# z's scale in two steps and ahead of turned x's low parts, nine tiles from the first table, the plan in five parts, and a new order in the eighth batch of an attention and expert kernel

## The chip, the cores and the metric

The kernel runs on one core of one Trainium2 chip. The metric is device time in microseconds (us) from one launch, as the median of several runs. TensorE (PE in the profile; PEld is its weight load) does the matmuls and transposes, ScalarE (ACT) and VectorE (DVE) the elementwise work, GpSimd (POOL) small chains, some elementwise work and the indirect DMAs, and SyncE (SP) issues the other DMAs. The engines run side by side, each through its own instructions in order, and wait for each other on semaphores.

## The reference, cut to what matters

```python
# x: (8, 512, 256), ctx: (8, 512, 192); 4 heads of 64; 8 experts, hidden size 1024, 2 experts for each token
x = x + tanh(g_xattn) * attention(_layernorm(x), ctx)     # _layernorm: eps 1e-5, no scale or bias
def _ln(x, scale, bias):                                  # EPS = 1e-6
    m = mean(x); v = mean(square(x - m))
    return (x - m) * rsqrt(v + EPS) * scale + bias
# the expert part is given _layernorm(x), so z = _ln(_layernorm(x)) and two normalisations stand one in the other
logits = _ln(xf, router_ln_scale, router_ln_bias) @ router_w.T + router_b
topw, topi = top_k(softmax(logits), 2);  topw = topw / sum(topw)
h = gelu(_ln(xf, ls, lb) @ W1.T + B1);   y = h @ W2.T + B2     # for each expert
x = x + tanh(g_ffn) * sum over the two chosen experts of weight * y
```

## The kernel before, in words

The work has two stages.

**Attention, eight batches of 16 units.** A unit `u` is one head of 128 queries. In unit `u` TensorE turns the probabilities (`turn(u)`), makes the scores of unit `u + 2` and multiplies the probabilities of unit `u - 1` with the values (`weigh`). ScalarE makes the exponential of unit `u + 1`, which opens its unit, and copies the turned probabilities of unit `u`. VectorE takes the maximum for unit `u + 2` (`row_max`) and the low parts of the turned probabilities (in the eighth batch there are none: the products there are of float32). Between these lie the side steps, placed by tables: `UNIT_OF` says in which unit TensorE does a step, `AT` where the others do theirs. The side steps of batch `b` prepare the next batch (turned x: `xT0`, `xT1`; keys, queries and values: `k`, `q`, `v`) and finish the batch before (`oT`, `out`: attention's output and the residual; z's statistics and scale; `z_norm`; turned z: `zT`; `logits`, twelve routing steps, `prefix`: each token's place among an expert's rows). Every operand is held as a high and a low float16 part.

GpSimd works through one list in each batch: the low parts of the context, the residual (`residual`, L690), `w1_scale` twice, the low parts of turned x (`turned_low`, L736), the scale of z (`scale_of_z`, L699 to L707), `w1_low` twice, the low parts of turned z, the scale of the next x (L678 to L681), and eight indirect DMAs that scatter the rows of two batches before into each expert's region (`scatter`, L728). `link` counts a semaphore up and waits for it between two steps that depend on each other. TensorE's step `q0` waits for the low parts of `xT1`; ScalarE's `z_norm` in units 7 and 8 waits for z's scale.

**Experts, 36 tiles of 256 rows.** A tile is a product with w1 (`hidden`), a gelu on ScalarE, high and low parts, a product with w2 (`back`), and an indirect DMA that adds the rows. TensorE runs `hidden(j + 1)`, turns the rows of tile `j + 2` (`rows_turn`, L1178) and then `back(j)`. Which expert and which rows a tile has stands in tables that VectorE computes (`plan`). The first table holds `EARLY_TILES` tiles; it is made in the eighth batch from the counts of the batches before. The other tables need all counts and are made in tiles 3 to 5: `plan_mixed`, `plan_halves`, `plan_late`. The rows of the first tile from a later table (`more_rows(EARLY_TILES - 2)` on SyncE) need `tables` at 3, the pad rows stored behind each region, and the last batch's scatter. In the tiles of `SCALAR_HIGH` ScalarE makes the high part of the hidden values, elsewhere VectorE. `PAIRS` tiles hold two halves of different experts.

In the eighth batch w2's pieces 2 to 13 are also split: `w2_high` on ScalarE (L897) and `w2_low` on VectorE (L1547), by the tables `LAST_W2_HIGH` and `LAST_W2_LOW`; pieces 0 and 1 are split in the first batch (`FIRST_W2`). `ROUTE` places the twelve routing steps.

## Time and profile before

| | us |
|---|---|
| median of 3 runs | 765.27 |
| the three runs | 764.75, 765.27, 769.51 |
| profiled execution, its own time | 769.73 |
| its span, first to last instruction | 768.0 |
| TensorE busy | 711.1 |
| VectorE busy | 595.5 |
| ScalarE busy | 448.3 |
| GpSimd busy | 369.6 |
| mean granted TensorE clock | 0.974 |

The profiled execution has 1.7 us outside its span. The expert stage runs from about 352 us to the end, so the attention batches fill a little under half of the span. Its time is that of the slowest of the three runs, 4.5 us over the median.

### The profile page before, as it was taken

What the parts mean: (1) busy time and instruction counts of PE and PEld (TensorE: products, weight loads), DVE (VectorE), ACT (ScalarE), POOL (GpSimd) and SP (SyncE); (2) the same over time, 40 slices, a digit from 0 to 9 for tenths busy, and PEclk for the clock granted to TensorE, in tenths of its full rate; (3) what the DMA queues carried; (4) which work ended last, traced back from release to release, by engine and by line L of the source; (5) the groups of instructions that cost most, each with busy time, mean ns of one, the idle gap of its engine ahead of it and who ended that gap; (6) DMA issues with size and microseconds to landing.
All of it is one profiled execution on the core that took longest, in us unless ns stands there. A gap on an engine that the chain in (4) does not pass through costs nothing.

```text
span 768.0 us, 22695 instructions
## 1 busy us (share of the span) xinstructions
PE 711.1 (93%) x7218; PEld 597.3 (78%) x7219; DVE 595.5 (78%) x1431; ACT 448.3 (58%) x905; POOL 369.6 (48%) x337
## 2 busy tenths in 40 slices
PE   8798989898989897888999899998999999999995
PEld 6566776767676766787888788998998899989984
DVE  6787999889898988877578877767777677777763
ACT  3687889888888886777665343344433333333321
POOL 3586547878888887434336332231330433223323
PEclk9898999999999999988999999999999999999998
DMA  8653444645454545564336422454227423222313
GB/s 230 199 144 98 111 132 123 176 124 174 122 176 114 157 106 184 187 194 162 81 54 183 73 51 48 97 140 125 44 50 254 69 42 55 45 52 41 55 16 40
DMA packets 68720, 86.92 MB, mean 113 GB/s; under 512 B 7200, under 2 KB 61728, under 8 KB 68448
## 3 DMA queue, kind: packets, MB, share of 16 engines
q1 hardware_dynamic: 55120, 67.63, 30.4%
q0 software_dynamic: 13520, 18.23, 13.7%
q8 instruction: 49, 0.80, 0.4%
q14 instruction: 31, 0.25, 0.1%
HBM read 44.25 MB, written 29.00 MB: 95 GB/s over the span
## 4 chain that ended last, share of the span: by engine, by line
PE 52%; POOL 16%; DVE 10%; issue 9%; ACT 8%; DMA 2%; DVEq 1%; ACTq 0%; POOLq 0%; SPq 0%
PE psum L1051 47%; POOL expert_rows L728 4%; POOL stage L717 3%; PE psum L1134 2%; ACT arena L904 2%; PE psum L1178 1%; POOL arena L685 1%; DVE arena L1547 1%; PE psum L1074 1%; POOL arena L736 1%; ACT arena L922 1%; DVE late L1701 1%; DMA out<-v_y,y_idx 1%; DVE v_z L1672 1%; DVE neg_max L1647 1%
## 5 line engine op out<-in xcount | busy, mean ns | idle before, releaser
L980 ACT ACTIVATE late<-psum,b_s 128x256 f32<-128x256 f32 (+1 forms) x320 | 124.9, 450 | 139.3 <-PE psum L1051 139.2
L1051 PE MATMUL psum<-arena,late 128*128 x1728 | 194.6, 273 | 1.0 <-DVE late L1701 0.6
L1051 PE MATMUL psum<-v_z,w_hi 128*128 128x256 f16 (+1 forms) x1248 | 186.9, 262 | 4.2 <-DVE v_z L1681 3.9
L1051 PEld LDWEIGHTS psum<-arena,late 128*128 128x128 f16 x1728 | 168.7, 98 | 21.2 <-issue 1.8
L1051 PE MATMUL psum<-v_z,w_lo 128*128 128x256 f16 x496 | 135.5, 273 | 0.0
L1051 PEld LDWEIGHTS psum<-v_z,w_hi 128*128 x1248 | 116.6, 98 | 17.4 <-issue 6.0
L798 POOL DMA_INDIRECT acc_rows<-v_y,y_idx x36 | 58.0, 1611 | 132.9 <-DVE v_y L1727 108.7
L798 POOL DMA_INDIRECT out<-v_y,y_idx x34 | 54.1, 1591 | 125.6 <-DVE v_y L1727 85.2
L1701 DVE TENSOR_TENSOR late<-late 128x512 f16<-128x512 f32 x144 | 98.5, 692 | 6.2 <-ACT late L993 2.1
L904 ACT ACTIVATE arena<-psum,neg_max 128x512 f32<-128x512 f32 x128 | 88.2, 690 | 11.8 <-DVE neg_max L1647 11.8
L1647 DVE TENSOR_REDUCE neg_max<-psum 128x1 f32<-128x512 f32 x128 | 87.1, 681 | 10.1 <-PE psum L1051 9.0
L1134 PE MATMUL psum<-ident,arena 128*128 128x128 f32 x512 | 83.2, 286 | 12.1 <-ACT arena L904 10.6
L1512 DVE TENSOR_TENSOR arena<-psum,arena 128x512 f16<-128x512 f32 x112 | 76.6, 684 | 16.0 <-ACT arena L922 15.5
L922 ACT ACTIVATE arena<-psum 128x512 f16<-128x512 f32 (+1 forms) x128 | 77.1, 602 | 7.6 <-PE psum L1134 7.4
L1051 PE MATMUL psum<-arena 128*128 128x512 f16 x256 | 78.9, 392 | 0.2 <-DMA arena<-arena 0.2
L908 ACT ACTIVATE v_z<-v_z 128x512 f16<-128x512 f32 x35 | 22.0, 630 | 91.0 <-DVE v_z L1672 91.0
L1699 DVE CAST late<-late 128x512 f16<-128x512 f32 x116 | 49.7, 428 | 28.7 <-ACT late L980 24.4
L1134 PEld LDWEIGHTS psum<-ident,arena 128*128 128x128 f32 x512 | 57.3, 145 | 17.5 <-ACT arena L904 12.5
L1051 PEld LDWEIGHTS psum<-v_z,w_lo 128*128 x496 | 48.7, 98 | 5.8
L1672 DVE TENSOR_SCALAR v_z<-psum,els_s,elb_s 128x256 f32<-128x256 f32 (+1 forms) x80 | 37.3, 513 | 16.9 <-issue 15.3
L1051 PEld LDWEIGHTS psum<-v_y,arena 128*128 128x128 f16 (+1 forms) x704 | 42.6, 120 | 9.4 <-issue 2.2
L717 POOL TENSOR_SCALAR stage<-stage 128x1024 f32<-128x1024 f32 x16 | 44.2, 2775 | 3.7 <-DMA stage<-in_w1T 3.0
(245 smaller groups left out, 1190.2 us busy)
## 6 DMA issues: line engine op xcount, KB each, us to landing
arena<-arena SPq DMA_DIRECT2D x96, 128.0 KB, 2.4
rows_r<-expert_rows SPq DMA_DIRECT2D x32, 260.0 KB
stage<-in_w1T SPq DMA_DIRECT2D x16, 512.0 KB, 5.9
arena<-in_x SPq DMA_DIRECT2D x8, 512.0 KB, 4.3
late<-in_x SPq DMA_DIRECT2D x8, 512.0 KB, 4.9
late<-in_w2T SPq DMA_DIRECT2D x8, 512.0 KB, 5.4
acc_rows<-late SPq DMA_DIRECT2D x8, 512.0 KB, 3.0
stage<-in_w2T SPq DMA_DIRECT2D x8, 512.0 KB, 5.2
```

The source lines that it names most:

```text
L717: pool.tensor_scalar(stage[s][:, :], stage[s][:, :], W_SCALE, None, ALU.mult).then_inc(stage_scaled, 1)
L798: pool.indirect_dma_start(to, bass.IndirectOffsetOnAxis(ap=y_idx[par][:, s:s + 1], axis=0), y_out[par][:, s, :], None, compute_op=ALU.add) ...
L904: act.activation(prob[t], bank_s[t], ACT.Exp, bias=neg_max[:, t:t + 1]).then_inc(exp_done, 1)
L922: act.activation(pT[t] if final else pT_hi[t], bank_t[t], ACT.Copy).then_inc(pT_hi_done, 1)
L980: last = act.activation(hid[:, m, cols], bank_h[m][:, cols], ACT.Gelu, bias=b1_s[:, bass.ds(e * HC + 2 * m + i, 1)], scale=1.0 / W_SCALE)
L1051: last = pe.matmul(dst, a, b_, start=start and i == 0, stop=stop and i == len(pairs) - 1)
L1134: last = pe.transpose(bank_t[t][:, k * P:(k + 1) * P], prob[t][:, k * P:(k + 1) * P], ident[:, :])
L1512: v.tensor_tensor(pT_lo[t], bank_t[t], pT_hi[t], ALU.subtract).then_inc(pT_lo_done, 1)
L1647: v.tensor_reduce(neg_max[:, t:t + 1], bank_s[t], AX.X, ALU.max, negate=True).then_inc(max_done, 1)
L1672: last = v.tensor_scalar(z_aff[:, c, s * wide:(s + 1) * wide], bank[:, c * TILE + s * wide:c * TILE + (s + 1) * wide], els_s[:, col], elb_ ...
L1699: v.tensor_copy(h_hi[h][:, cols], hid[:, m, :]).then_inc(h_hi_done, 1)
L1701: v.tensor_tensor(h_lo[h][:, cols], hid[:, m, :], h_hi[h][:, cols], ALU.subtract).then_inc(h_lo_done, 1)
```

## The change

- **z's scale.** The two normalisations one in the other were two reciprocal roots, joined by seven linked steps. As var / (var + 1e-5) + 1e-6 over var + 1e-5 is one fraction, the whole scale is (var · (1 + 1e-6) + 1e-11) to the power -0.5, which is two linked steps. `scale_of_z(b - 1)` now stands ahead of the low parts of turned x in GpSimd's list.
- **First batch.** Pieces 0 and 1 of w2 are split in units 7 and 9 instead of 13 and 14; ScalarE's copies of w1's pieces go to units 5, 6, 11, 12 instead of 4, 5, 10, 11.
- **Eighth batch.** Pieces 8 to 10 of w2 are split two to three units earlier, the twelve routing steps end in unit 13, `prefix` is in unit 14 instead of 15, `gap` in unit 14 instead of 15, and `w2_low` of piece 13 comes behind the last `normalise`.
- **Experts.** Nine tiles instead of seven come from the first table and from `SCALAR_HIGH`; sixteen instead of eighteen are late ones, and the pairs are tiles 16 to 19 instead of 14 to 17. The plan is made in five parts, with a tile between each two.

```diff
-SCALAR_HIGH = range(7)
-EARLY_TILES, SINGLE_TILES = 7, 3
-LATE_TILES, MIXED_TILES, PAIRS = 18, 7, 4
+SCALAR_HIGH = range(9)
+EARLY_TILES, SINGLE_TILES = 9, 3
+LATE_TILES, MIXED_TILES, PAIRS = 16, 7, 4
...
-              "z_stats": (3, 3, 4, 4), "o_norm": (5, 9, 14), "w1_first": (4, 5, 10, 11)}
-        LAST_O_NORM = (5, 9, 13)
-        LAST_W2_HIGH = {0: (2,), 2: (3,), 3: (4,), 4: (5,), 5: (6,), 6: (7,), 11: (8,), 12: (9,), 13: (10,), 14: (11, 12)}
-        LAST_W2_LOW = {1: (2,), 3: (3,), 4: (4,), 5: (5,), 6: (6,), 7: (7,), 12: (8,), 13: (9,), 14: (10, 11)}
-        FIRST_W2 = {13: 0, 14: 1}
+              "z_stats": (3, 3, 4, 4), "o_norm": (5, 9, 14), "w1_first": (5, 6, 11, 12)}
+        LAST_O_NORM, LAST_GAP = (5, 9, 13), 14
+        LAST_W2_HIGH = {0: (2,), 2: (3,), 3: (4,), 4: (5,), 5: (6,), 6: (7,), 9: (8,), 10: (9,), 11: (10,), 14: (11, 12)}
+        LAST_W2_LOW = {1: (2,), 3: (3,), 4: (4,), 5: (5,), 6: (6,), 7: (7,), 10: (8,), 11: (9,), 12: (10,), 14: (11,)}
+        FIRST_W2 = {7: 0, 9: 1}
...
+        LAST_ROUTE = {(12, 3): (0, 1, 2, 3), (13, 0): (4, 5, 6, 7), (13, 1): (8, 9, 10, 11)}
+        LAST_UNIT = {"prefix": 14}
...
-            X_STEPS, Z_STEPS = 2, 7
+            X_STEPS, Z_STEPS = 2, 2
...
-                link(z_step, c + 1, pool.tensor_scalar(rs[:, 2, :], var, LN_EPS, None, ALU.add))
-                link(z_step, c + 2, pool.tensor_tensor(rs[:, 3, :], rs[:, 2, :], half[:, :], ALU.pow))
-                link(z_step, c + 3, pool.tensor_tensor(rs[:, 4, :], rs[:, 3, :], rs[:, 3, :], ALU.mult))
-                link(z_step, c + 4, pool.tensor_tensor(rs[:, 5, :], rs[:, 4, :], var, ALU.mult))
-                link(z_step, c + 5, pool.tensor_scalar(rs[:, 5, :], rs[:, 5, :], LN2_EPS, None, ALU.add))
-                link(z_step, c + 6, pool.tensor_tensor(rs[:, 6, :], rs[:, 5, :], half[:, :], ALU.pow))
-                link(z_step, c + 7, pool.tensor_tensor(rs[:, 7, :], rs[:, 3, :], rs[:, 6, :], ALU.mult))
+                link(z_step, c + 1, pool.tensor_scalar(rs[:, 2, :], var, 1.0 + LN2_EPS, LN_EPS * LN2_EPS, ALU.mult, ALU.add))
+                link(z_step, c + 2, pool.tensor_tensor(rs[:, 7, :], rs[:, 2, :], half[:, :], ALU.pow))
...
+                if b > 0:
+                    scale_of_z(b - 1)
                 for step in steps_of(b):
                     if step.kind == "xT":
                         turned_low(step)
-                if b > 0:
-                    scale_of_z(b - 1)
...
             normalise(B - 1, NT_TOK - 1, (B - 1) % 2)
+            w2_low(PROBS - 1)
...
             tile(3, 1)
             plan_mixed()
             tile(4, 0)
+            plan(FULL_TILES, HALVES_AT, gone[:, 0:1], TILE, big, big_weight)
+            v.wait_ge(tables, 3)
+            tile(5, 1)
             plan_halves()
-            tile(5, 1)
+            tile(6, 0)
+            plan(HALVES_AT, SLOTS, gone[:, 0:1], P, half_left, half_weight)
+            v.wait_ge(tables, 4)
+            tile(7, 1)
             plan_late()
-            tile(6, 0)
+            tile(8, 0)
```

**GpSimd, one middle batch.** `mv` are the statistics, `rs` the scales, `arena<-rows_r,arena` the low parts of turned x, `w_lo<-stage,w_hi` those of w1. Before:

```order
L717 TENSOR_SCALAR stage<-stage 128x1024 x2
L736 TENSOR_TENSOR arena<-rows_r,arena 128x512 x2
L699 TENSOR_TENSOR rs<-mv,minus 128x4
L700 TENSOR_SCALAR rs<-mv 128x4
L701 TENSOR_TENSOR rs<-rs,half 128x4
L702 TENSOR_TENSOR rs<-rs 128x4
L703 TENSOR_TENSOR rs<-rs,mv 128x4
L704 TENSOR_SCALAR rs<-rs 128x4
L705 TENSOR_TENSOR rs<-rs,half 128x4
L706 TENSOR_TENSOR rs<-rs 128x4
L707 TENSOR_TENSOR rs<-rs 128x4
L712 TENSOR_TENSOR w_lo<-stage,w_hi 128x1024 x2
```

Changed:

```order
L714 TENSOR_SCALAR stage<-stage 128x1024 x2
L701 TENSOR_TENSOR rs<-mv,minus 128x4
L702 TENSOR_SCALAR rs<-mv 128x4
L703 TENSOR_TENSOR rs<-rs,half 128x4
L704 TENSOR_TENSOR rs<-rs 128x4
L733 TENSOR_TENSOR arena<-rows_r,arena 128x512 x2
L709 TENSOR_TENSOR w_lo<-stage,w_hi 128x1024 x2
```

z's chain is 4 instructions instead of 9, and it went ahead of the two low parts of turned x, which `q0` waits for.

**VectorE, end of the eighth batch.** `logit`, `tmp`, `top` and `hots` are routing steps, `arena<-late,arena` and `arena<-stage,arena` are `w2_low`, `v_z` and `extras` belong to the first tile's rows, `place` to `slot_i` is `prefix`, `p_inv` and `late<-psum,p_inv` are `normalise`. Before, the last stretch:

```order
L1675 COPY extras<-rows_r 128x8
L1547 SCALAR_TENSOR_TENSOR arena<-late,arena 128x1024
L1681 TENSOR_TENSOR v_z<-v_z 128x512
L1547 SCALAR_TENSOR_TENSOR arena<-late,arena 128x1024
L1430 TENSOR_TENSOR place<-psum,base 128x32
L1433 TENSOR_TENSOR base<-psum,base 128x8
L1434 TENSOR_TENSOR placed<-hots,place 128x64
L1436 TENSOR_REDUCE slot_f<-placed 128x8
L1438 CAST slot_i<-slot_f 128x8
L1655 RECIPROCAL p_inv<-psum 128x4
L1657 TENSOR_TENSOR late<-psum,p_inv 128x256
```

Changed, the routing steps and `prefix`:

```order
L1398 TENSOR_REDUCE top<-tmp 128x4
L1400 TENSOR_TENSOR hots<-code,top 128x32
L1421 TENSOR_TENSOR hot<-hots 128x32
L1422 TENSOR_TENSOR top<-top 128x4
L1649 RECIPROCAL p_inv<-psum 128x4
L1651 TENSOR_TENSOR late<-psum,p_inv 128x256
L1545 SCALAR_TENSOR_TENSOR arena<-stage,arena 128x1024
L1429 TENSOR_TENSOR place<-psum,base 128x32
L1432 TENSOR_TENSOR base<-psum,base 128x8
L1433 TENSOR_TENSOR placed<-hots,place 128x64
L1435 TENSOR_REDUCE slot_f<-placed 128x8
L1437 CAST slot_i<-slot_f 128x8
```

Changed, the last stretch:

```order
L1669 COPY extras<-rows_r 128x8
L1545 SCALAR_TENSOR_TENSOR arena<-late,arena 128x1024
L1675 TENSOR_TENSOR v_z<-v_z 128x512
L1649 RECIPROCAL p_inv<-psum 128x4
L1651 TENSOR_TENSOR late<-psum,p_inv 128x256
L1545 SCALAR_TENSOR_TENSOR arena<-late,arena 128x1024
```

`prefix` went ahead of the first tile's rows, and the last `normalise` stands ahead of one `w2_low` that it stood behind.

**VectorE, behind tile 3.** `big_weight` is the last preparation of the mixed tiles' plan. Before:

```order
L1615 CAST big<-cnt_j 128x8
L1616 TENSOR_TENSOR big_weight<-gone_step,big 128x8
L1564 SCALAR_TENSOR_TENSOR cum<-one,big 128x8
L1565 TENSOR_TENSOR past<-tile_f,cum 128x56
L1567 TENSOR_TENSOR past_n<-past,big_weight 128x56
L1568 TENSOR_REDUCE tab<-past 128x7
```

Changed:

```order
L1613 CAST big<-cnt_j 128x8
L1614 TENSOR_TENSOR big_weight<-gone_step,big 128x8
L1695 TENSOR_TENSOR late<-late 128x512 x2
L390 TENSOR_LOAD tile_expert
L390 ISA x2
L1666 ISA
```

The plan proper (from `cum` on) no longer follows at once; the next tile's low parts and its rows come first.

## Rows read from the trace of the kernel before

**Rows 1.** Page, part 1: busy time of each engine.

```profile
PE 711.1 (93%) x7218; PEld 597.3 (78%) x7219; DVE 595.5 (78%) x1431; ACT 448.3 (58%) x905; POOL 369.6 (48%) x337
```

**Rows 2.** Busy time by stretch; then the granted clock, DMA share, GB/s.

```profile
640.00:680.00 40.00, 40.00 (x369) 36.00 (x367) 29.28 (x67) 13.41 (x30) 9.54 (x6) 1.00 0.29 50
```

**Rows 3.** TensorE in time order, end of the first batch.

```profile
67.23 0.84 PE L1051 MATMUL psum<-v_z,arena 128*128 128x65 f16 x12 [1.29 <-DVE arena L1512]
```

**Rows 4.** Busy time by stretch, start of the second batch.

```profile
68.00:70.00 2.00, 2.00 (x10) 1.47 (x9) 1.15 (x4) 1.78 (x3) 1.20 (x1) 0.50 0.61 217
...
70.00:72.00 2.00, 2.00 (x20) 1.94 (x19) 1.81 (x3) 0.60 (x1) 1.92 (x2) 0.50 0.00 0
```

**Rows 5.** Time order in the fourth batch around z's scale, engine by engine.

```profile
157.44 0.38 DVE L1352 BATCH_NORM_AGGREGATE mv<-stats 128x2 f32<-128x6 f32 x4 [0.16 <-DVE stats L1347]
...
157.62 2.26 POOL L736 TENSOR_TENSOR arena<-rows_r,arena 128x512 f16<-128x512 f32 x2
...
159.85 0.19 POOL L699 TENSOR_TENSOR rs<-mv,minus 128x4 f32<-128x4 f32 x1
...
161.74 0.20 POOL L702 TENSOR_TENSOR rs<-rs 128x4 f32<-128x4 f32 x1 [0.18 <-POOL rs L701]
...
161.52 1.46 PE L1051 MATMUL psum<-arena,wqo 128*128 128x512 f16 x6
...
164.75 1.09 ACT L867 ACTIVATE rows_b<-late,rs 128x256 f32<-128x256 f32 x2 [1.04 <-POOL rs L707]
```

**Rows 6.** ScalarE exponentials that open units 7 and 8, second and sixth batch.

```profile
85.30 0.68 ACT L904 ACTIVATE arena<-psum,neg_max 128x512 f32<-128x512 f32 x1
...
88.94 0.67 ACT L904 ACTIVATE arena<-psum,neg_max 128x512 f32<-128x512 f32 x1
...
238.66 0.68 ACT L904 ACTIVATE arena<-psum,neg_max 128x512 f32<-128x512 f32 x1
...
243.29 0.67 ACT L904 ACTIVATE arena<-psum,neg_max 128x512 f32<-128x512 f32 x1
```

**Rows 7.** Time order around z's scale in the eighth batch.

```profile
317.64 0.19 POOL L699 TENSOR_TENSOR rs<-mv,minus 128x4 f32<-128x4 f32 x1 [8.79 <-DVE mv L1352]
...
320.34 1.19 POOL L704 TENSOR_SCALAR rs<-rs 128x4 f32<-128x4 f32 x1 [0.20 <-POOL rs L703]
...
323.64 1.09 ACT L867 ACTIVATE rows_b<-late,rs 128x256 f32<-128x256 f32 x2 [2.02 <-POOL rs L707]
...
325.36 0.66 PE L1134 MATMUL psum<-ident,arena 128*128 128x128 f32 x4 [2.35 <-ACT arena L904]
```

**Rows 8.** TensorE and VectorE in time order, end of the eighth batch.

```profile
340.19 0.66 PE L1178 MATMUL psum<-ident,rows_r 128*128 128x128 f32 x4 [1.46 <-DVE late L1657]
...
342.19 0.17 PE L1051 MATMUL psum<-hot,before 128*128 128x8 f16 x1 [0.91 <-DVE hot L1422]
...
349.82 1.94 PE L1074 MATMUL psum<-ident,late 128*128 128x128 f32 x8 [3.13 <-DVE late L1657]
...
334.85 2.36 DVE L1547 SCALAR_TENSOR_TENSOR arena<-late,arena 128x1024 f16<-128x1024 f32 x1
...
337.57 0.19 DVE L1393 TENSOR_TENSOR tmp<-logit,top 128x32 f32<-128x32 f32 x1
...
340.05 1.22 DVE L1547 SCALAR_TENSOR_TENSOR arena<-late,arena 128x1024 f16<-128x1024 f32 x1
```

**Rows 9.** VectorE and TensorE where the seventh batch meets the eighth.

```profile
299.98 2.63 DVE L1438 CAST slot_i<-slot_f 128x8 int32<-128x8 f32 x1
...
303.90 0.63 PE L1074 MATMUL psum<-ident,late 128*128 128x128 f32 x4 [3.13 <-DVE late L1657]
```

**Rows 10.** TensorE and the transfer queue in the first expert tiles.

```profile
417.81 0.39 PE L1051 MATMUL psum<-v_z,w_hi 128*128 128x256 f16 x2 [0.48 <-DVE v_z L1681]
...
425.38 0.63 PE L1178 MATMUL psum<-ident,rows_r 128*128 128x128 f32 x4 [2.16 <-issue]
...
421.93 8.45 SPq L571 DMA_DIRECT2D rows_r<-expert_rows  x3
```

27 lines of the change are left out of this document (12 added, 15 removed).

## The prediction

> **What bounds the kernel now.** I read the page's busy times first: TensorE is busy 93% of the span [rows 1]. The busy times by stretch divide this: a stretch of the expert tiles is full at full clock [rows 2], so nothing but less TensorE work or a stall can move it. The attention batches are a ring of TensorE, ScalarE and VectorE, each nearly full, in which a wait of one is soon a wait of all. The stalls and the granted clock in time order then say where time can come from. There are five places: the end of the first batch [rows 3, 4], z's scale in the middle batches [rows 5, 6], the same in the eighth [rows 7], the eighth's end [rows 8], and the rows of the eighth tile [rows 10]. A sixth, at the meeting of batches seven and eight [rows 9], isn't touched, but matters for what the profiled execution stands for.
>
> **The base.** The profiled execution took 769.73 us, 4.5 over the median of 765.27. In it a cast of eight numbers on VectorE took 2.63 us, and TensorE then stood 3.13 us [rows 9], after which its clock was down for a while. That is about what separates the slowest run from the other two, so I take it as a thing that happens in some executions, and carry my sum from 769.73 over to the median as a difference.
>
> The Trainium skill (SBUF — State Buffer, "Who interferes with whom") says that VectorE and GpSimd share a port pair that one instruction holds to its end, while the other blocks fully. The long cast fits it [rows 9].
>
> **z's scale, middle batches.** Before, GpSimd does the low parts of turned x at 157.62 (2.26 us), then z's chain from 159.85; ScalarE waited 1.04 us for its end [rows 5]. The new chain is the old one up to its fourth instruction, with the last product in that place: that starts 1.89 after the first (161.74 - 159.85), so the chain takes some 2.05 instead of 4.8. But it stands first now and must wait for z's statistics, which end at 157.44 + 0.38 = 157.82; with 0.18 for the hand-over it runs 158.00 to 160.05, the low parts to 162.31, and `q0` on TensorE, which needs them, starts at 162.35 instead of 161.52 [rows 5]: 0.83 later, in each of six batches, since the same three distances repeat in them.
>
> What this costs depends on ScalarE. It waits for `q0`, copies it, and goes on to z's rows. From the exponential that opens unit 7 to that of unit 8 it takes 3.64 in the second batch, where z's scale was in time, and 4.63 in the sixth, where it wasn't [rows 6]; the units behind are equally long in both, so this goes one to one into the time. Changed, both become 3.64 + 0.83 = 4.47. Two batches lose 0.8 each, four gain some 0.2: **+0.8**. Bounds: 0 (the delay is taken up behind) to +2.
>
> **First batch.** Splitting two pieces of w2 in units 13 and 14 costs ScalarE and VectorE about 1 us each, and TensorE stands before the second batch, last 1.29 [rows 3]. Its clock then falls to 0.50 for 4 us in which it is busy throughout [rows 4]: 2.0 lost. In units 7 and 9 ScalarE has gaps of 0.9 while it waits for `q0` and `q1`, but VectorE's `w2_low` (1.22 in the row of [rows 8]) waits for the copy and holds up the next maxima. Following the three engines through units 4 to 15 in the new order, I get the twelfth unit 3 us late, and the second batch's start where it was, within 0.2. The gain is then the clock: **-2.0**, if TensorE's new short stalls in units 9 to 12 (I count four of about 1 us) don't bring the clock down there. If they do: 0.
>
> **Eighth batch, z's scale.** The old chain began at 317.64 and one of its steps was stretched to 1.19; ScalarE waited 2.02 for it, and TensorE stood 2.35 and ran slowly behind it [rows 7]. The new chain is done at 319.7, before ScalarE comes at 321.6, and no low parts of x stand here. So the exponential comes 2.0 earlier, and the slow stretch behind it (about 1.5) goes too.
>
> **Eighth batch, order.** The stalls before are 1.46, 0.91 and 3.13 [rows 8], the last because three things of VectorE stand ahead of the last `normalise`. Now ScalarE has two `w2_high` in units 9 and 10, where it also copies turned z, so TensorE waits for exponentials there (0.8 and 1.2), and eats what z's scale gave. GpSimd's residual (2.4 us) holds up one `w2_low`, as it did before, when it made it 2.36 instead of 1.22 [rows 8]; the routing behind it reaches its twelfth step (0.19 for one and about 0.22 with the hand-over) at 339.0 to 339.6. `prefix` is now ahead of `weigh(13)`, the first rows' turning, `turn(15)` and two more `weigh`, and TensorE has nothing left from 335.8 on: a new stall of **3.2 to 3.4**, and some 3 to 4 us at half clock behind it. The work behind it ends at 344.6 to 345.2, `normalise` follows at once (0.6), and the transposes of `oT0` start at 345.4 to 346.0 instead of 349.82 [rows 8]: 3.9 to 4.4 earlier. Before, those and the first products after them ran at half clock, 1.5 lost; now the stall ahead of them is short. Between -3.9 and -5.9 I take **-5.0**. A bound on the poor side is -2 (half of it lost to clock or to another late w2 piece).
>
> **Experts.** The rows of tile 7 were asked for at 421.93 and TensorE stood 2.16 for them; 0.48 more at 417.81 is for low parts that stood behind the plan [rows 10]. Now tile 7's rows come from the first table, and those of tile 9, the first that needs the pads, the scatter and the second table, are due two tiles, some 22 us, later. VectorE's longest block of planning goes from 29 linked steps to 18, at some 0.21 each from 6.1 to 3.8 us. Together **-2.7** (2.16 and 0.48). ScalarE takes the high parts of two more tiles, where it is half idle. Pairs and the copy of the accumulated rows to the output move by two tiles, at the same cost. Bounds: -1.5 (a later wait takes the place of half) to -3.5 (VectorE's earlier freedom saves something more).
>
> **Sum.** 0.8 - 2.0 - 5.0 - 2.7 = -8.9: 769.73 becomes 760.8, and the median **756.4**.
>
> **Rivals.**
> 1. *The clock still falls in the first batch.* Between units 9 and 12 TensorE would be idle about 4 us in 10, where before the fall it was idle a little more densely. For it: the nearness; against: no single stall over 1.2. It gives 756.4 + 2.0 = 758.4. Chance 0.2.
> 2. *The long cast in most runs.* Nothing in the change moves the cast against the residual it meets, so its chance should stay one to two in four. If the middle run has it: 756.4 + 4.5 = 760.9. By the port rule of the Trainium skill (SBUF — State Buffer, same section) it is settled by which of two instructions starts first, which a tenth of a microsecond may turn. Chance 0.17.
> 3. *The eighth batch gives little.* `prefix` waits longer, the clock stays down into the first tile: -2 instead of -5, so 759.4. Chance 0.13.
> 4. *Slower: the clock falls in every batch at `q0`.* The wait of 0.83 before `q0` is new in six batches. If it brings the clock down each time, each costs about 2.0 as in [rows 4]; six cost 12, and 756.4 + 12 = 768.4, slower by 0.4%; with up to four falls it would still be a gain. Against it: TensorE has other short waits in the middle batches now, and the full clock outlasts them. Chance 0.03.
> 5. *The change doesn't do what it says in the tiles*: the later table is needed as early as before. 756.4 + 2.7 = 759.1. Little speaks for it. Chance 0.03.
>
> **How the numbers follow.** The forecast as it stands, within about 2 either way, has 0.44. About 1% (7.7 us) is what a measurement of this kernel can tell from no change; the line for faster is 757.6. The likeliest case lies below it in most of its spread (0.38), rival 1 with a third (0.07), small unpriced gains and the rest add 0.06: faster 0.51. Slower by over 1% needs more than rival 4: 0.03. The rest is 0.46. The range reaches from 752.5 (both upper ends of the gains) to 761.5 (rival 2 with a little).
>
> **What would show it.** In the changed profile: z's chain of some 2.05 ahead of two low parts, `q0` 4.5 after the statistics' end, and 4.5 between the two exponentials in all middle batches; full clock at the start of the second batch; no wait of ScalarE for z's scale in the eighth; a stall of about 3 ahead of `prefix` and none over 0.5 ahead of `oT0`; no stall for rows in tiles 7 to 9. It is wrong if the ring makes up the late `q0`, if the first batch comes out longer than before, or if the stall at `prefix` is far from 3.

## The result, and the profile after

The changed kernel takes 766.43 us in the median of 20 runs (762.54 to 768.26), the kernel before 771.03 in 20 runs (764.75 to 776.99): a ratio of 0.9941, 95% interval 0.9926 to 0.9957, or 4.6 us less. The prediction was 756.4, in a range of 752.5 to 761.5, and was wrong. The three runs that it started from are the two lowest of those twenty (764.75, 765.27) and the fifth (769.51): 5.8 us of the miss is there. The other 4.3 are the change's own size, 8.9 forecast and 4.6 measured.

The profiled execution took 762.98, its span 761.2. It can be cut at landmarks that both kernels have, which makes two executions comparable piece by piece. Here it is for all kernels of this study. "First exp." is the start of ScalarE's first exponential; "1, 2", "3-7" and "8" are the attention batches from exponential to exponential, the eighth up to the first product of tile 0; "to 11" runs on to the turning of tile 11's rows, "end" from there to the last instruction, and "sum" from the first exponential to the end. Ratios are to the kernel before, timed on the same chips.

| kernel | median us (runs) | ratio, 95% | first exp. | 1, 2 | 3-7 | 8 | to 11 | end | sum |
|---|---|---|---|---|---|---|---|---|---|
| before | 771.03 (20) |  | 28.7 | 75.4 | 192.1 | 55.3 | 118.9 | 297.5 | 739.3 |
| changed | 766.43 (20) | 0.9941, 0.9926-0.9957 | 27.5 | 75.3 | 192.7 | 52.4 | 114.8 | 298.5 | 733.7 |
| changed, again | 766.00 (6) | 0.9944, 0.9922-0.9966 | 31.3 | 74.5 | 192.8 | 51.7 | 114.7 | 299.9 | 733.6 |
| low parts first | 759.33 (6) | 0.9861, 0.9835-0.9886 | 29.6 | 74.5 | 188.4 | 51.9 | 114.7 | 299.2 | 728.6 |
| residual behind cast | 761.06 (6) | 0.9879, 0.9855-0.9904 | 29.6 | 75.3 | 192.8 | 48.4 | 115.0 | 298.6 | 730.1 |
| first batch undone | 765.35 (9) | 0.9934, 0.9904-0.9964 | 29.9 | 75.4 | 192.7 | 50.6 | 114.7 | 299.4 | 732.8 |
| order undone | 765.46 (10) | 0.9937, 0.9916-0.9958 | 27.4 | 75.4 | 192.8 | 51.5 | 115.2 | 300.6 | 735.4 |
| piece 10 behind | 765.70 (10) | 0.9944, 0.9922-0.9967 | 27.6 | 75.3 | 192.7 | 50.7 | 115.6 | 299.1 | 733.5 |
| stall filled | 765.42 (12) | 0.9926, 0.9903-0.9949 | 29.8 | 75.5 | 192.9 | 51.2 | 115.4 | 298.8 | 733.8 |
| prefix behind | 765.36 (6) | 0.9927, 0.9902-0.9952 | 30.6 | 75.6 | 192.8 | 50.8 | 115.5 | 299.7 | 734.4 |
| tiles undone | 769.55 (12) | 0.9970, 0.9945-0.9996 | 31.5 | 74.6 | 192.9 | 53.5 | 119.1 | 297.9 | 737.9 |
| start apart | 768.07 (6) | 0.9951, 0.9933-0.9970 | 32.5 | 75.2 | 192.8 | 52.4 | 114.7 | 298.9 | 733.9 |
| two gains | 754.39 (5) | 0.9786, 0.9766-0.9806 | 28.6 | 73.4 | 188.2 | 46.7 | 114.7 | 299.2 | 722.2 |
| two gains, order | 754.26 (6) | 0.9784, 0.9755-0.9814 | 29.9 | 73.6 | 188.2 | 46.5 | 114.7 | 300.5 | 723.5 |

The column of batches 3 to 7 repeats within 0.2 us in all kernels that do the same there. First exp. doesn't: 27.5 in one profile of the changed kernel and 31.3 in the other, with 733.7 and 733.6 from there on. The first two batches together repeat within about 1 and the last column within 2; the eighth is 51.7 and 52.4 in the two profiles of the changed kernel, and 50.6 to 53.5 over all six that do the same there. In the first two batches and the eighth the spread goes with how long TensorE's granted clock is down, which differs from one execution to the next: the first batch with the new tables takes 36.5 to 36.8 us in the four profiles where the half clock ends about 4 us behind the first exponential, and 37.3 to 37.8 in the eight where it ends 6.3 to 6.9 behind it. In the eighth batch the 50.6 goes with 10.2 us of half clock, and the 53.5 with 16.3.

The page's first part, to be read against [rows 1]:

```profile
PE 708.4 (93%) x7218; PEld 595.6 (78%) x7219; DVE 592.0 (78%) x1423; ACT 451.4 (59%) x913; POOL 357.9 (47%) x297
```

TensorE is busy 2.7 us less for the same number of instructions; its mean granted clock is 0.980 instead of 0.974. The fourth batch around z's scale, engine by engine in order of time (start, duration, engine, line; in brackets the wait and what ended it), against [rows 5]:

```profile
156.96 0.38 DVE L1351 BATCH_NORM_AGGREGATE mv<-stats 128x2 f32<-128x6 f32 x4 [0.16 <-DVE stats L1346]
...
157.52 0.20 POOL L701 TENSOR_TENSOR rs<-mv,minus 128x4 f32<-128x4 f32 x1 [0.37 <-DVE mv L1351]
...
159.38 0.20 POOL L704 TENSOR_TENSOR rs<-rs 128x4 f32<-128x4 f32 x1 [0.18 <-POOL rs L703]
...
159.53 2.28 POOL L733 TENSOR_TENSOR arena<-rows_r,arena 128x512 f16<-128x512 f32 x2
...
161.96 1.24 PE L1050 MATMUL psum<-arena,wqo 128*128 128x512 f16 x5 [0.75 <-POOL arena L733]
...
164.03 1.08 ACT L864 ACTIVATE rows_b<-late,rs 128x256 f32<-128x256 f32 x2
```

z's chain takes 2.06 (157.52 to 159.58), as forecast, the low parts follow it, and `q0` starts 4.62 behind the statistics' end, with a wait of 0.75 that it didn't have. ScalarE's copy of `q0` waits 1.81 for it, and its rows no longer wait for the scale. From the exponential that opens unit 7 to that of unit 8 it takes 4.53 to 4.55 in all six batches, where [rows 6] had 3.64 in one and 4.63 in another.

Where the first batch meets the second, against [rows 3, 4], TensorE in time order, then the busy times by stretch (the figure behind the five engines is the granted clock):

```profile
69.09 0.63 PE L1073 MATMUL psum<-ident,late 128*128 128x128 f32 x4 [0.75 <-DVE late L1651]
```

```profile
68.00:70.00 2.00, 1.25 (x19) 0.93 (x18) 1.82 (x5) 1.89 (x4) 1.32 (x1) 1.00 0.78 245
...
70.00:72.00 2.00, 2.00 (x27) 1.77 (x25) 1.85 (x4) 1.77 (x4) 1.92 (x2) 1.00 0.02 7
```

The clock stays at 1.00, its full 2.4 GHz. But inside the first batch, where the splitting now stands, this appears on VectorE, ScalarE and TensorE:

```profile
47.64 1.23 DVE L1545 SCALAR_TENSOR_TENSOR arena<-late,arena 128x1024 f16<-128x1024 f32 x1 [0.80 <-ACT arena L894]
...
50.42 0.69 ACT L901 ACTIVATE arena<-psum,neg_max 128x512 f32<-128x512 f32 x1 [1.21 <-DVE neg_max L1641]
...
51.13 0.52 PE L1050 MATMUL psum<-v_z,arena 128*128 128x65 f16 x12 [1.28 <-DVE arena L1511]
```

`w2_low` waits 0.80 for ScalarE's high part and takes 1.23; the next maximum is late, ScalarE waits 1.21 for it, and TensorE 1.28. The eighth batch around z's scale, against [rows 7]:

```profile
316.88 0.19 POOL L701 TENSOR_TENSOR rs<-mv,minus 128x4 f32<-128x4 f32 x1 [8.78 <-DVE mv L1351]
...
318.73 0.27 POOL L704 TENSOR_TENSOR rs<-rs 128x4 f32<-128x4 f32 x1 [0.18 <-POOL rs L703]
...
320.74 1.08 ACT L864 ACTIVATE rows_b<-late,rs 128x256 f32<-128x256 f32 x2
...
322.45 0.66 PE L1133 MATMUL psum<-ident,arena 128*128 128x128 f32 x4 [0.20 <-ACT arena L901]
```

The chain is done at 319.0, before ScalarE comes. The waits of 2.02 and 2.35 are gone. Then the eighth's end, against [rows 8]:

```profile
338.02 0.17 PE L1050 MATMUL psum<-hot,before 128*128 128x8 f16 x1 [2.75 <-DVE hot L1421]
...
338.39 1.95 PE L1050 MATMUL psum<-v_y,arena 128*128 128x65 f32 x8
...
346.18 1.94 PE L1073 MATMUL psum<-ident,late 128*128 128x128 f32 x8
...
332.23 2.38 DVE L1545 SCALAR_TENSOR_TENSOR arena<-stage,arena 128x1024 f16<-128x1024 f32 x1
...
337.68 0.19 DVE L1421 TENSOR_TENSOR hot<-hots 128x32 f16<-128x32 f32 x1
...
345.61 0.42 DVE L1651 TENSOR_TENSOR late<-psum,p_inv 128x256 f32<-128x256 f32 x1
```

```profile
335.00:340.00 5.00, 2.25 (x25) 2.04 (x24) 4.62 (x19) 3.34 (x6) 0.00 (x0) 0.79 0.94 311
...
340.00:345.00 5.00, 5.00 (x26) 5.00 (x26) 3.26 (x8) 3.43 (x6) 3.02 (x3) 0.50 0.39 136
...
345.00:350.00 5.00, 5.00 (x33) 4.35 (x33) 4.53 (x10) 2.53 (x5) 4.09 (x4) 0.69 0.53 146
```

The stall ahead of `prefix` is 2.75, and the transposes of `oT0` follow without one. But the clock is at 0.50 for some 10 us, and a `weigh` that takes 1.00 just ahead of the stall takes 1.95 behind it. The meeting of batches seven and eight looks as in [rows 9]. In the tiles, against [rows 10], TensorE waits for no rows in tiles 7 to 9; a wait of 0.77 ahead of a later product, at 443.39 in the kernel before, stands at 457.42 now:

```profile
299.24 2.62 DVE L1437 CAST slot_i<-slot_f 128x8 int32<-128x8 f32 x1
...
299.47 2.35 POOL L692 TENSOR_TENSOR late<-late,tanh_bo 128x1024 f32<-128x1024 f32 x1
...
303.14 0.63 PE L1073 MATMUL psum<-ident,late 128*128 128x128 f32 x4 [3.12 <-DVE late L1651]
```

```profile
457.42 0.39 PE L1050 MATMUL psum<-v_z,w_hi 128*128 128x256 f16 x2 [0.77 <-DVE v_z L1675]
```

### The profile page after: what moved, and what is told of

Same layout as the page of the kernel before. It is cut to its first block, busy times and chain, and to the rows that moved or that the text cites. A ratio compares the mean times of both kernels' runs of the same rounds, so it can differ in the third digit from the quotient of the medians.

```text
span 761.2 us, 22560 instructions
## 1 busy us (share of the span) xinstructions
PE 708.4 (93%) x7218; PEld 595.6 (78%) x7219; DVE 592.0 (78%) x1423; ACT 451.4 (59%) x913; POOL 357.9 (47%) x297
## 4 chain that ended last, share of the span: by engine, by line
PE 56%; POOL 12%; DVE 10%; ACT 10%; issue 8%; DMA 2%; DVEq 1%; ACTq 0%; POOLq 0%
PE psum L1050 51%; POOL expert_rows L725 4%; ACT arena L901 2%; PE psum L1133 2%; POOL arena L733 2%; PE psum L1177 2%; DVE neg_max L1641 2%; ACT arena L919 1%; DVE arena L1511 1%; POOL late L692 1%; PE psum L1073 1%; POOL arena L687 1%; DMA out<-v_y,y_idx 1%; ACT rows_b L864 1%; DVE stats L1346 1%
## 5 line engine op out<-in xcount | busy, mean ns | idle before, releaser
L795 POOL DMA_INDIRECT acc_rows<-v_y,y_idx x40 | 64.9, 1623 | 147.5 <-DVE v_y L1721 122.2
L795 POOL DMA_INDIRECT out<-v_y,y_idx x30 | 47.2, 1573 | 110.9 <-DVE v_y L1721 70.8
L1693 DVE CAST late<-late 128x512 f16<-128x512 f32 x108 | 46.5, 431 | 24.6 <-ACT late L977 20.8
L1666 DVE TENSOR_SCALAR v_z<-psum,els_s,elb_s 128x256 f32<-128x256 f32 (+1 forms) x80 | 37.3, 512 | 18.8 <-issue 16.2
```

The lines of the kernel that those rows point to most:

```text
L795: pool.indirect_dma_start(to, bass.IndirectOffsetOnAxis(ap=y_idx[par][:, s:s + 1], axis=0), y_out[par][:, s, :], None, compute_op=ALU.add) ...
L1666: last = v.tensor_scalar(z_aff[:, c, s * wide:(s + 1) * wide], bank[:, c * TILE + s * wide:c * TILE + (s + 1) * wide], els_s[:, col], elb_ ...
L1693: v.tensor_copy(h_hi[h][:, cols], hid[:, m, :]).then_inc(h_hi_done, 1)
```

## The experiments

Each kernel but the last two is the changed kernel with one idea in it, so its sum in the table is to be compared with 733.7 and 733.6. By sums a difference of about 1 us can be told where the clock is down about as long in both, or less where it lies in one column; by the timed ratios about 2 us. The ratios are what compares kernels timed on different chips, since the kernel before had medians of 769.71, 770.87 and 771.38 beside them.

**The changed kernel again.**

> The changed kernel again, on the chip of the three runs that go with it, as their base. Theory: about 4.5 us under the kernel before (0.994), both a few us over the 765.27 and 756.4 that the prediction worked with, since its three runs of before stood low. The cast of slot_i takes about 2.6 us again where the seventh batch meets the eighth, if it is a thing of every execution; if it is a thing of some executions (the prediction's view), it takes 0.2 us in most of them, and a profile has one chance in three to show it.

766.00 us, and 769.71 for the kernel before in 15 runs, none under 767.44. The cast took 2.62 us here, and 2.61 to 2.65 in every other profile of a kernel that leaves it where it was, eleven with that of before. So it is no thing of some executions, and both kernels stand higher than the three runs had said. The difference between the two profiles of one kernel, 3.6 us, is all ahead of the first exponential. Behind it the differences cancel: the first two batches and the eighth are 0.8 and 0.7 shorter here, the last column 1.4 longer. In this profile the clock falls once more inside the first batch, in unit 10. And behind the same stall at `prefix`, of 2.77, it is back after 3.4 us instead of 10.2; TensorE then waits 0.77 for the last `normalise`, which it didn't in the first profile:

```profile
56.00:58.00 2.00, 2.00 (x18) 1.66 (x19) 1.90 (x4) 0.53 (x2) 1.86 (x1) 0.51 1.14 217
...
342.00:344.00 2.00, 1.69 (x21) 1.72 (x22) 1.97 (x6) 1.91 (x4) 0.00 (x0) 0.69 0.94 295
...
346.00:348.00 2.00, 2.00 (x20) 2.00 (x19) 2.00 (x5) 1.75 (x3) 1.70 (x2) 0.95 0.81 290
```

```profile
349.22 1.06 PE L1073 MATMUL psum<-ident,late 128*128 128x128 f32 x8 [0.77 <-DVE late L1651]
```

**z's scale behind the low parts again.**

```diff
-                if b > 0:
-                    scale_of_z(b - 1)
                 for step in steps_of(b):
                     if step.kind == "xT":
                         turned_low(step)
+                if b > 0:
+                    scale_of_z(b - 1)
```

> From the changed kernel, the two-step scale of z goes back behind the low parts of turned x on GpSimd. Theory (z's scale first makes q0 late, and the ring passes that on one to one): the interval from the exponential of unit 7 to that of unit 8 falls from 4.54 to 3.6 to 3.75 us in the second to the seventh batch; six times 0.9 is 5 us off the changed kernel, some 761 where that has 766. The chain then ends at about 2.26 + 2.05 behind the statistics, and ScalarE may wait up to 0.2 for it. Rival (the four batches whose interval was 4.64 to 4.79 before had something else late too, not z's scale alone): only two batches win 0.9, about 2 us. Second rival (the ring is bound elsewhere in the batch and makes the late q0 up again): batch periods of 38.6 to 39.0 stay, no gain, within 1 us of the changed kernel.

759.33 us; 5.0 to 5.1 less in the sum, and batches 3 to 7 are 4.3 shorter, 0.87 each. In the fourth batch, GpSimd, TensorE and the exponentials of units 7 and 8:

```profile
157.61 2.27 POOL L733 TENSOR_TENSOR arena<-rows_r,arena 128x512 f16<-128x512 f32 x2
...
159.84 0.20 POOL L701 TENSOR_TENSOR rs<-mv,minus 128x4 f32<-128x4 f32 x1
...
161.52 0.81 PE L1050 MATMUL psum<-arena,wqo 128*128 128x512 f16 x3
...
160.95 0.68 ACT L901 ACTIVATE arena<-psum,neg_max 128x512 f32<-128x512 f32 x1
...
164.58 0.67 ACT L901 ACTIVATE arena<-psum,neg_max 128x512 f32<-128x512 f32 x1
```

`q0` is back at the time of [rows 5] and waits for nothing; the chain of two steps ends at 161.9, well before ScalarE wants it at 163.60, and the interval is 3.63. The first theory holds to its number. Putting the chain first cost 0.9 in each of six batches, which is more than its shortness brought there.

**The residual behind the cast.**

```diff
                 else:
+                    pool.wait_ge(rows_ready, b - 1)
                     residual(b - 1)
```

> From the changed kernel, with one wait added: in the eighth batch GpSimd's residual of the seventh starts only when VectorE's last normalise of the batch before has its rows ready, so that the cast of slot_i and the residual cannot meet. Theory (the cast of 0.2 us is held to 2.6 us by the residual, TensorE then stands 3.1 us for the normalise behind it, and its clock stays down to about 307 us): the cast takes about 0.2 us, the stall of 3.12 before the transposes of oT falls to under 1, and the time falls by 3 to 4.5 us. Rival (the residual in its new place meets another VectorE instruction, or it makes the scatter and the low parts of w1 behind it late): the cast is short, but another stall takes its place and the gain is under 1 us. Second rival (the clock falls there anyway): the gain is the 2.4 us of the stall alone.

761.06 us, 3.5 less in the sum, 3.3 to 4.0 of it in the eighth batch. VectorE, GpSimd and TensorE:

```profile
301.33 0.18 DVE L1438 CAST slot_i<-slot_f 128x8 int32<-128x8 f32 x1
...
301.60 2.37 POOL L692 TENSOR_TENSOR late<-late,tanh_bo 128x1024 f32<-128x1024 f32 x1
...
302.80 0.63 PE L1074 MATMUL psum<-ident,late 128*128 128x128 f32 x4 [0.69 <-DVE late L1652]
```

The cast is 0.18, the stall 0.69, and the granted clock 1.00 from 290 to 335. As the Trainium skill has it (SBUF — State Buffer, "Who interferes with whom"), VectorE and GpSimd share a port pair and one blocks the other to the end of its instruction; the cast of 2.62 beside a residual of 2.35 agrees, and its 0.18 when the two are apart. Rival 2 took the meeting for a matter of a tenth of a microsecond, and it isn't: in all eleven profiles the cast's record begins 0.2 to 0.3 us before the residual's and ends just behind it. It was the cast that was held each time, though its record begins first.

**Undoing the first batch's tables.**

```diff
-"w1_first": (5, 6, 11, 12)}
+"w1_first": (4, 5, 10, 11)}
-        FIRST_W2 = {7: 0, 9: 1}
+        FIRST_W2 = {13: 0, 14: 1}
```

> From the changed kernel, the first batch's tables go back (w2's pieces 0 and 1 split in units 13 and 14, ScalarE's copies of w1 in units 4, 5, 10, 11). Theory (in the changed kernel the first batch is 2.1 us longer, and the second no longer runs its first units at half clock, worth 3.1): the first batch goes from 37.5 back to about 35.4, the second from 37.8 to about 40.9, and the kernel is 1.0 us slower than the changed one, some 767. The prediction's own view (second batch starts where it did, the clock is worth 2.0) gives 2.0 slower, some 768. Rival (the longer first batch comes from z's new place or from the run's start, not from these tables): the first batch stays at 37 or so and the clock falls too, 3 us slower.

765.35 us. The first batch went to 35.9 and the second to 39.5; together 75.4, against 75.3 and 74.5 in the two profiles of the changed kernel. The stall of 1.29 and the half clock are both back:

```profile
68.86 0.84 PE L1050 MATMUL psum<-v_z,arena 128*128 128x65 f16 x12 [1.29 <-DVE arena L1511]
```

```profile
70.00:72.00 2.00, 2.00 (x9) 1.47 (x8) 1.15 (x4) 1.41 (x3) 1.57 (x1) 0.52 0.39 138
```

So the tables gave 0 to 0.9. The 0.9 is the fairer figure, since the half clock behind the first exponential, ahead of anything that the tables move, lasted 4.5 here, 4.3 in the second profile and 6.6 in the first. Like with like, the first batch lost 0.8, and the second gained 1.7 by the clock.

At the meeting of batches seven and eight this profile shows one thing more: the cast took 2.61 and TensorE stood its 3.12, and the clock stayed up.

```profile
305.62 0.63 PE L1073 MATMUL psum<-ident,late 128*128 128x128 f32 x4 [3.12 <-DVE late L1651]
```

```profile
306.00:308.00 2.00, 2.00 (x20) 1.89 (x19) 1.80 (x3) 1.17 (x3) 1.70 (x2) 1.00 0.22 71
```

The eighth batch was 50.6, 2.2 longer than with the cast free: that is about what the stall alone is longer. What came on top in the changed kernel's own profiles (51.7 and 52.4) goes with the clock, down for 6.8 and 3.4 us behind this stall.

**Undoing the eighth batch's order** (all its tables, `prefix` and `gap` in unit 15, the last `w2_low` ahead of the last `normalise`).

```diff
-        LAST_W2_LOW = {..., 10: (8,), 11: (9,), 12: (10,), 14: (11,)}
+        LAST_W2_LOW = {..., 12: (8,), 13: (9,), 14: (10, 11)}
-        LAST_UNIT = {"prefix": 14}
+        LAST_UNIT = {}
```

> From the changed kernel, the eighth batch's order goes back (tables of w2's pieces, routing, prefix and gap in unit 15, the low part of piece 13 ahead of the last normalise); z's two-step scale stays. Theory (of the 3.6 us that the eighth batch and the first tile gained, z's scale gave 2.2 and the order 1.4, since the stall at prefix and the half clock behind it ate the rest): 1.4 us slower than the changed kernel, within 0.5. The prediction's split (2.0 for z's scale and its slow stretch 1.5, the rest the order, 5.0 in all) gives about 1.5 to 3 slower. Rival (z's scale gives nothing without the order, since w2's pieces on ScalarE in units 11 and 12 are late next): 3.6 slower.

765.46 us. The sum is 1.8 longer, but not where the order acts: the eighth batch is 51.5 and with the next column 166.8, where the changed kernel has 167.2 and 166.4. The 167.2 is the pair to it, with the clock down equally long in both, for 3.4 us behind the cast's stall and for 10.2 at the batch's end. The rest is in the last column. TensorE ahead of `oT0`, and far behind it:

```profile
345.29 1.94 PE L1073 MATMUL psum<-ident,late 128*128 128x128 f32 x8 [2.76 <-DVE late L1652]
...
610.63 0.66 PE L1177 MATMUL psum<-ident,rows_r 128*128 128x128 f32 x4 [1.84 <-DMA rows_r<-expert_rows]
```

The old order has its stall of 2.76 at `oT0` instead of `prefix`, with 1.45 and 0.90 ahead of it, and comes out even. The second row, a load of rows behind the copy of the accumulated rows on SyncE's queue, is a wait that varies (0 in the first profile of the changed kernel, 0.98 in the second, 1.84 here) and makes most of the spread of the last column. The prediction had the copy's move at no cost; in the kernel before TensorE waits for no rows there.

**The low part of piece 10 behind the routing.**

```diff
-11: (9,), 12: (10,), 14: (11,)}
+11: (9,), 13: (10,), 14: (11,)}
```

> From the changed kernel, the low part of w2's piece 10 is made on VectorE in unit 13 of the eighth batch instead of unit 12, behind the routing steps of that unit's gaps instead of ahead of them. Theory (the piece, at 332.23 for 2.38 us under GpSimd's residual, holds the routing back, and prefix on TensorE waits for it): routing ends about 2 us sooner, the stall ahead of prefix falls from about 3 to about 1 us, the clock does not fall to half after it, and the kernel gains 2 to 5 us on the changed one. Rival (the piece behind the routing holds the row maximum or the normalise of the next unit instead): the stall at prefix goes, one of about 1.2 to 2.4 comes behind it, and the gain is within 1 us.

765.70 us, 0.2 less in the sum. TensorE:

```profile
336.60 0.17 PE L1050 MATMUL psum<-hot,before 128*128 128x8 f16 x1 [1.26 <-DVE hot L1421]
...
344.64 0.73 PE L1073 MATMUL psum<-ident,late 128*128 128x128 f32 x3 [1.73 <-DVE late L1651]
```

The stall at `prefix` fell to 1.26, one of 1.73 came ahead of `oT0`, and the clock fell at both. That is what the rival said.

**The stall filled.**

```diff
                     turn(g, u)
+                    if final and u == UNITS - 2:
+                        for _ in range(48):
+                            pe.matmul(bank_s[0][:, 0:P], ones[:, :], ones[:, :], start=True, stop=True)
```

> From the changed kernel, with 48 products of a matrix of ones (128x128, into a bank that nothing reads) added on TensorE in unit 14 of the eighth batch, ahead of prefix, where it stood idle for 2.75 us. They compute nothing that is used. Theory (the stall itself brings the clock down, and the 10 us behind it at half clock are what the prediction missed): the added products fill the stall, the clock stays at 1.00 through 338 to 348, and although the kernel does more work it is 2 to 3.5 us faster than the changed one, some 763. Rival (the clock falls for the whole stretch's idle time, or by something else than this stall): the clock is at 0.50 after 338 as before, and the time is the same or up to 1 us longer. Second rival (VectorE is the bound behind prefix): the clock stays up but the products wait for VectorE instead, and less than 1 us is gained.

765.42 us, the same sum. TensorE, then its clock:

```profile
337.83 2.84 PE L1188 MATMUL psum<-ones 128*128 128x128 f16 x48
...
347.65 0.66 PE L1073 MATMUL psum<-ident,late 128*128 128x128 f32 x2 [1.73 <-DVE late L1654]
```

```profile
342.00:344.00 2.00, 2.00 (x20) 2.00 (x20) 1.14 (x6) 1.42 (x5) 0.00 (x0) 1.00 0.29 68
...
348.00:350.00 2.00, 2.00 (x11) 1.77 (x10) 2.00 (x5) 0.97 (x2) 1.70 (x2) 0.50 0.60 144
```

The clock stays at 1.00 through the work behind `prefix`, which shows that the idle stretch had brought it down. Yet nothing is won: TensorE arrives sooner at `oT0` and stands 1.73 there for the last `normalise`, ahead of which VectorE has a `w2_low` and tile 0's low parts, and was busy 14.2 of the 16 us up to 350. From `prefix` to the end of that `normalise` it takes 6.75 here and 6.76 in the second profile of the changed kernel, against 8.01 in the first, where the clock was down for 10.2. So with the clock up VectorE's list sets this time, as the second rival has it; with the clock down TensorE is the later one and waits for nothing. That it is the list is concluded from these waits: VectorE itself stood idle 0.90 in this stretch, and no run took work off it there.

**prefix behind weigh(13).**

```diff
-        LAST_UNIT = {"prefix": 14}
+        LAST_UNIT = {"prefix": 14.5}
```

(and piece 10 in unit 13, as above)

> From the changed kernel, prefix stands behind weigh(13) on TensorE instead of ahead of it, and the low part of w2's piece 10 is made in unit 13. Theory (work of its own fills what was left of the stall): no stall over 0.5 at prefix; the clock stays at 1.00 there; the next thing late is the last normalise on VectorE, with a stall of 1.7 to 3 ahead of the transposes of oT, and the clock falls behind that one instead. The first product of tile 0 comes about 1 to 2 us sooner than in the changed kernel, and the whole gains 0 to 1.5 us. Rival (the stall at oT is short enough to leave the clock up): 3 us. Second rival (nothing before oT matters, since VectorE's list sets its time): 0.

765.36 us, sum 734.4: nothing gained. TensorE's wait at `prefix` is 0.43, and waits of 1.48, 0.38 and 1.27 follow it. The first product of tile 0 comes 0.9 to 1.6 sooner, and 0.7 of that is lost by tile 2.

**Undoing the tiles and the plan.**

```diff
-EARLY_TILES, SINGLE_TILES = 9, 3
+EARLY_TILES, SINGLE_TILES = 7, 3
```

(with the high parts, late tiles and places of the plan that go with it)

> From the changed kernel, seven tiles from the first table again, seven whose high part ScalarE makes, eighteen late ones, and the plan in three parts at its old places. Theory (the stall of 2.16 for the rows of tile 7 and 0.48 for the low parts behind the plan come back): 2.5 us slower than the changed kernel, some 768.5, with TensorE idle about 2.2 at the rows' turning 60 us into the expert tiles. Rival (with the expert stage beginning 4 us sooner against the scatter, the stall for tile 7's rows is longer than 2.16): 3 to 6 slower. Second rival (the two more tiles with ScalarE's high parts are what saves): the stall is there, but less than 1 us comes of it.

769.55 us, a ratio of 0.9970: 2.0 to 2.2 us slower than the changed kernel by the ratios, whose intervals overlap, and 4.3 by the sums. TensorE again waits for the rows of tile 7:

```profile
426.36 0.63 PE L1177 MATMUL psum<-ident,rows_r 128*128 128x128 f32 x4 [2.69 <-DVE tile_row L1575]
```

The stretch to tile 11 is 4.0 longer in itself, the last column 0.7 to 2.0 shorter. Net 2.0 to 3.3, around the theory's 2.5; what is left of the sum's 4.3 is the eighth batch, in which the clock was down for 6.8 us behind the cast's stall and from 343 to 353 behind the one at `prefix`.

**The start.**

```diff
+            v.wait_ge(x_scale_ready, 1)
             split_projection("k", wk_hi, wk_lo)
```

> From the changed kernel, VectorE waits for x's scale before it splits the first projection, at the start of the run, so that none of its instructions meets GpSimd's chain. Theory (that chain's steps of 0.2 us take 0.5 to 2.5 us each where they meet VectorE's, by chance, and this is most of what makes runs of one kernel differ by 5 us): the chain takes 1.5 to 1.8 us, the first exponential comes at 27 to 28 us in the profile, and the runs lie within 3 us of each other, with a median 1 to 2 us below the changed kernel's. Rival (the start's spread comes from the transfers of x and the context, or from the clock): the chain is short, but the first exponential still comes at 27 to 31 us and the runs differ by 5.

768.07 us in six runs from 766.0 to 768.4, a ratio of 0.9951 where the changed kernel has 0.9944. GpSimd's step before its root, in the second profile of the changed kernel, and the end of the chain here:

```profile
7.63 2.10 POOL L681 TENSOR_SCALAR rs<-mv 128x4 f32<-128x4 f32 x1
```

```profile
9.69 0.20 POOL L683 TENSOR_TENSOR rs<-rs 128x4 f32<-128x4 f32 x1 [0.18 <-POOL rs L682]
...
12.34 1.01 PE L1050 MATMUL psum<-arena,wk_hi 96*128 96x512 f16 x2 [3.24 <-DVE arena L1369]
```

The step was held to 2.10, against 0.50 in the first profile; apart from VectorE the chain is through at 9.89 instead of 11.71. But the keys came later, TensorE stood 3.24 for them, its clock was down from 11.5 to 18.3, and the first exponential came at 32.5. The runs do lie closer together (2.4 us), though six runs are few to say so. What sets the start is then not this meeting alone, and a cure for it wasn't found. Over all fourteen profiles the first exponential goes with how long the clock was down before 23 us: 27.4 to 28.6 in the four where it wasn't, 28.7 to 30.6 in the seven where it was for 3.4 us, and 31.3 to 32.5 in the three where it was for 6.8. Whether the clock makes the start late, or both come of something else, was not tested.

**The two gains together, and with a new order.** The first has the edits of the second and third experiment. The other adds the two of `prefix` behind `weigh(13)`; on VectorE it puts the last `normalise` ahead of the first tile's rows, and the copies for `oT` ahead of the second tile's rows and of a `w2_low`; and on TensorE:

```diff
-            rows_turn(1, 1)
             finish("oT0", "oT1")
+            rows_turn(1, 1)
```

> From the changed kernel, the scale of z behind the low parts of turned x, and the residual of the eighth batch behind the last normalise of the seventh: the two edits that gained, together. Theory (they lie in different batches and add): from the first exponential to the end 5.0 and 3.5 us less than the changed kernel's 733.6, so 725.1, and a ratio to the kernel before of about 0.982. Rival (one needs what the other moved: with the cast free, the eighth batch is bound by z's chain or by w2): 6 us or less of the 8.5.

754.39 us, 0.9786 (0.9766 to 0.9806) of the kernel before and about 12 less than the changed one. The sum is 722.2, 11.4 less: 5.4 in the second to the seventh batch, 5.0 to 5.7 in the eighth, 0.2 to 1 in the first. The parts add, and 2.9 more came than the theory's 8.5. Of this 1.7 lies in the eighth batch, against the kernel with the cast alone free. Up to `prefix` the two are the same (38.6 us), with stalls of 2.75 in both; behind it the clock was down for 10.2 us there and for 3.4 here. Up to 1 more is the first batch, where it was down for 3.7 behind the first exponential instead of 6.6. So most of the 2.9 goes with the clock and not with the edits. Of the two fastest kernels this is the simpler.

> The same two edits, with prefix behind weigh(13), the low part of piece 10 in unit 13, the last normalise ahead of the first tile's rows on VectorE, and the transposes of oT ahead of the second tile's rows on TensorE. Theory (TensorE's clock falls only where it stands over about 1.5 us, and each stall of the eighth batch's end is then under that): the clock stays at 1.00 from unit 9 to the tiles, tile 0 starts 2 to 4 us sooner, and from the first exponential the run takes 721 to 723. Rival (VectorE's list sets the time of tile 0's low parts, in whatever order): a stall of 2 to 3 us stands ahead of hidden(0) instead, its clock falls there, and the time is within 1 us of the two edits alone.

754.26 us, the same. TensorE waits 0.42 at `prefix`, and then 1.55 for ScalarE's copy, 0.82 at `oT0` and 0.65 at tile 0, and the clock falls for 3.4 us although none of these waits is over 1.55. The last `normalise` ends 2.4 sooner than without the new order, tile 0's low parts 1.6 later. The eighth batch is 46.5 against 46.7, as the rival said. With the old and the changed one the end of the eighth batch was run in five orders, and they take the same time within about 1 us.

## Why the prediction was wrong, step by step

**The base** failed first. "That is about what separates the slowest run from the other two, so I take it as a thing that happens in some executions": the cast of 2.63 is in every profile. The profiled 769.73 was an ordinary execution, near the 771.03 of twenty runs, and the two runs at 765 were rare ones. Had the sum been left at the profiled execution's own time, it would have said 760.8. The miss would still have been 5.6. Rival 2, which priced this cast at 760.9, was 4.5 nearer, with the same wrong idea that the cast comes by chance.

**z's scale, middle batches.** The mechanism was right (chain of 2.05, `q0` 0.8 later, 4.47 between the exponentials; measured 2.06, 0.8 and 4.54). The term was +0.8, and the profiles give +1.5 (0.91 in the second batch, 0.6 in the next five). What the sum left out is that the same two-step chain in its old place gives 3.63 in all six, 5.4 less; that was in the rows, since 157.62 + 2.26 + 2.05 = 161.93 lies before 163.71, where ScalarE began to wait for the scale [rows 5].

**First batch, -2.0.** The step that failed is "the second batch's start where it was, within 0.2". The clock stayed up at the second batch's start, as forecast, and was worth 3.1 between the two profiles and not 2.0: in the kernel before it was down for 6.8 us there, from 66.5 to 73.3, of which the two rows of [rows 4] show the middle. But the first batch came out 2.1 longer, which leaves -1.0. Of the 2.1, 1.2 stands ahead of unit 4, before the tables differ, and goes with the longer half clock behind the first exponential. The two gains together make the fairer pair with the kernel before, as this half clock (3.7 and 3.6 us) and the second batch's interval of 3.64 are the same in both: the first batch is 36.5 against 35.4, and the first two together 73.4 against 75.4. So the tables gave 0.9 against the tables undone and 2.0 against the kernel before. That the last figure is the forecast's is luck: the two errors, 1.1 us of first batch put at nothing and a clock worth 3.1 put at 2.0, cancel. I had counted the gaps of ScalarE in units 7 and 9 as room, but the piece needs ScalarE and then VectorE, and VectorE had none: a wait of 0.80, then 1.21, then 1.28.

**Eighth batch, z's scale.** The wait of 2.02 went, and ScalarE's rows came 2.2 earlier, measured from the batch's start. The 2.0 was right; and the half clock from 325.9 to 329.3 that stood behind the wait in the kernel before is gone, as forecast.

**Eighth batch, order.** Of -5.0 for the batch -3.6 came (2.9 up to tile 0, 0.7 behind it). The stall at `prefix` was 2.75, near the 3.2 to 3.4 said. "Some 3 to 4 us at half clock behind it" and "now the stall ahead of them is short" (so full clock for `oT0`) failed: in this profile the half clock lasted from 338 to 348. It isn't one number. In eight profiles with this order and its stall of 2.74 to 2.77 the clock was down for 10.2 us in five and for 3.4 in three, and from `prefix` to the first product of tile 0 it took 9.7 to 9.9 in the five and 8.0 to 8.1 in the three. So the forecast of 3 to 4 us fits three of eight executions, and the others cost 1.8 more. With the order undone the time is the same within the spread of about 1, and three other orders gave nothing: with the clock down TensorE is late itself, and with it up it waits for VectorE's last `normalise` (0.77 to 1.73) or for tile 0's low parts (0.65). z's scale gave the 3.6; the order gave 0, within about 1.

**Experts, -2.7.** -2.5 between the profiles (-3.5 to tile 11, +1.0 behind it), 2.0 to 3.3 by undoing it. Right, with one part wrong: "Pairs and the copy of the accumulated rows to the output move by two tiles, at the same cost". A load behind the copy now stalls TensorE by 0 to 1.84. In the first profile, where that stall is 0, about half of the +1.0 stands at the pairs: the longest wait there, for VectorE's low parts, went from 1.08 to 1.41.

The sum of the terms as measured between the two profiled executions is +1.5 - 1.0 - 3.6 - 2.5 = -5.6 from the first exponential on, where -8.9 was said. The profile's remaining 1.2 is the start's chance, and so, as said, are some 1.2 of the first batch.

**The rivals.** 1 did not come in the first profile, but in three of the twelve with the new tables the clock did fall there, in unit 10, for 3.4 us, the second profile of the changed kernel among them. It cost some 0.3 and not 2.0: from the opening of unit 10 to the batch's end it took 12.7, against 12.4 in the first profile. 3 was half right: the batch gave 3.6, and the clock did stay down up to the first tile. 4 and 5 did not come: in no profile did the clock fall in batches 3 to 7.

## What to carry to other kernels

Before a median of three runs is used as a base, hold it against the profiled execution: a spread of 5 us between three runs says that the median is uncertain by as much, and a long instruction in one profile isn't an accident until a second profile lacks it. When a chain gets shorter, ask first whether it is now in time in its old place; moving it ahead of work that the critical engine wants pays only for what was late. And where several engines are nearly full, a gap on one is no room for work that then needs another: each of the orders tried at the eighth batch's end moved the stall, and none shortened the stretch by more than its spread. Last, what a stall costs in clock is a range: price it from several profiles of the same kernel before it goes into a sum.
